# Attention scores as plain fp32 matmuls, softmax sums turned in blocks, and the feed-forward one step closer to its attention step

### What does this kernel compute?

```python
x = x + attn(cond(x, ...), ...)                 # a state-space mixer: 8 batches, 32 heads
q, k, v = (x @ Wq.T, x @ Wk.T, x @ Wv.T)        # 8 query heads, 4 key heads of 32
q, k = rope(rms(q)), rope(rms(k))
scores = einsum("bghtd,bgsd->bghts", q, k_all) / 16
scores = where(allowed, scores, -inf)           # the last 128 positions
o = einsum("bghts,bgsd->bghtd", softmax(scores), v_all)
h = bitlinear(o @ Wo.T, w1)                     # row scaled by 127/max|row|, rounded; w1 rounded to -1, 0, 1
x = x + bitlinear(gelu(h), w2)
```

### What does the change do?

- The scores are computed by one plain fp32 product of keys and queries in place of three fp32r products of parts; the low parts and their subtractions on VectorE go.
- The sums of the probabilities are turned in blocks of 32x32 on VectorE, so that each block's one distinct column is left in 8 columns; the reciprocals are taken of those 128x8 numbers, and turned back in blocks from a broadcast source. `weights_out(n)`, which does this and scales the result, stands at the end of step n and no longer at the start of step n+1.
- The projection is quantised straight from PSUM; ScalarE's copy `ao_sb` goes.
- The unpacking of the turned, quantised input (`input_out`) goes from ScalarE to VectorE, except for the last batch.
- The input transposes and the hidden layer of batch n-1 and the turning of its predecessor's hidden rows are now in step n; the output of batch n-3 stays in step n. The loop has eight steps and a tail written out.
- ScalarE does a gelu of one column after the copies of each step but the first, ahead of the wait for the hidden layer.
- The PSUM banks of the turned hidden rows (now bank 0, bank 4 for the last batch) and of the outputs (half of bank 7, banks 1 to 3 for the last three) change, and the waits with them.

```diff
-        kq_hi = sb("kq_hi", [P, 2, 512], F32R)
-        kq_lo = sb("kq_lo", [P, 2, 512], F32R)
+        kq = sb("kq", [P, 2, 512])
...
-        ao_sb = y_flat[:, 14080:14592].rearrange("p (s n) -> p s n", s=2)
+        tsum = y_flat[:, 14080:14336]
+        rsmall = y_flat[:, 14336:14344]
...
+        def turned_bank(m):
+            return bank[:, 4 if m == B - 1 else 0, :]
+        def output_bank(m):
+            return bank[:, 7, 2 * T:4 * T] if m < B - 3 else bank[:, m - B + 4, 0:DM]
...
+            def high_halves(m):
+                nc.scalar.activation(gqT[:, m % 2, :], turned_bank(m).bitcast(F16), ACT.Identity, bias=magic[:, 2:3]).then_inc(s_gte, 1)
             keys_out(0)
             keys_out(1)
             exps(0)
-            for n in range(B + 3):
-                s = n % 2
+            for n in range(B + 1):
                 if n < B:
-                    probabilities_out(n, 0, 2)
-                if 0 <= n - 2 < B:
-                    act.wait_ge(s_xt, n - 1)
-                    if n >= 4:
-                        act.wait_ge(s_h, n - 3)
-                    nc.scalar.activation(xqT[:, s, :, :].rearrange("p k n -> p (k n)"), bank[:, 7, 0:P].bitcast(F16), ACT.Identity,
-                                         bias=magic[:, 2:3]).then_inc(s_xte, 1)
-                if n < B:
-                    probabilities_out(n, 2, 4)
+                    probabilities_out(n, 0, 4)
+                    if n:
+                        nc.scalar.activation(std[:, 0:1], ones[:, 0:1], ACT.Gelu)
+                else:
+                    act.wait_ge(s_xt, B)
+                    act.wait_ge(s_h, B - 2)
+                    nc.scalar.activation(xqT[:, (B - 1) % 2, :, :].rearrange("p k n -> p (k n)"), bank[:, 7, 0:P].bitcast(F16),
+                                         ACT.Identity, bias=magic[:, 2:3]).then_inc(s_xte, 1)
                 if n + 2 < B:
                     keys_out(n + 2)
-                if 0 <= n - 1 < B:
-                    act.wait_ge(s_ao, n)
-                    if n >= 3:
-                        act.wait_ge(s_xq, n - 2)
-                    nc.scalar.copy(ao_sb[:, 1 - s, :], bank[:, 7, 0:DM]).then_inc(s_aoe, 1)
-                if 0 <= n - 2 < B:
-                    if n >= 4:
-                        act.wait_ge(s_gq, n - 3)
-                    act.wait_ge(s_h, n - 1)
-                    nc.scalar.activation(hid[:, s, :], bank[:, 5:7, :].rearrange("p a n -> p (a n)"),
-                                         ACT.Gelu, scale=back[:, 0, n - 2:n - 1]).then_inc(s_gelu, 1)
+                if n:
+                    m = n - 1
+                    if m >= 2:
+                        act.wait_ge(s_gq, m - 1)
+                    act.wait_ge(s_h, m + 1)
+                    nc.scalar.activation(hid[:, m % 2, :], bank[:, 5:7, :].rearrange("p a n -> p (a n)"),
+                                         ACT.Gelu, scale=back[:, 0, m:m + 1]).then_inc(s_gelu, 1)
                 if n + 1 < B:
                     exps(n + 1)
+            act.wait_ge(s_gt, B - 1)
+            act.wait_ge(s_f, B - 3)
+            high_halves(B - 2)
...
-            def low_keys(n):
-                w = 2 * P if n < 2 else 4 * P
-                dve.wait_ge(s_kte, n + 1)
-                if n >= 2:
-                    dve.wait_ge(s_sc, 4 * n - 4)
-                nc.vector.tensor_tensor(kq_lo[:, n % 2, 0:w], bank[:, 0, 0:w], kq_hi[:, n % 2, 0:w].bitcast(F32),
-                                        ALU.subtract).then_inc(s_klo, 1)
...
-            for n in range(B + 4):
-                s = n % 2
-                if 0 <= n - 1 < B:
-                    m, t = n - 1, 1 - s
-                    dve.wait_ge(s_pv, m + 1)
-                    if m:
-                        dve.wait_ge(s_o, m)
-                    nc.vector.reciprocal(rsum, bank[:, 7, 2 * T:4 * T]).then_inc(s_dve, 1)
-                    dve.wait_ge(s_dve, step.next())
-                    if m >= 2:
-                        dve.wait_ge(s_ao, m - 1)
-                    nc.vector.tensor_tensor(oT[:, t, :, :].rearrange("p e n -> p (e n)"), bank[:, 7, 0:2 * T], rsum,
-                                            ALU.mult).then_inc(s_o, 1)
-                if 0 <= n - 4 < B:
-                    m = n - 4
-                    dve.wait_ge(s_f, m + 1)
-                    if m >= 2:
-                        dve.wait_ge(s_out[s], 16 * (m // 2))
-                    nc.vector.scalar_tensor_tensor(o_out[:, s, :], bank[:, 0, 0:DM], back[:, 1, m:m + 1], x1[:, m, :],
-                                                   ALU.mult, ALU.add).then_inc(s_fin, 1)
+            def weights_out(m):
+                dve.wait_ge(s_pv, m + 1)
+                if m:
+                    dve.wait_ge(s_o, m)
+                nc.vector.transpose(tsum, bank[:, 7, 2 * T:4 * T]).then_inc(s_dve, 1)
+                dve.wait_ge(s_dve, step.next())
+                nc.vector.reciprocal(rsmall, tsum.rearrange("p (c j) -> p c j", j=32)[:, :, 0]).then_inc(s_dve, 1)
+                dve.wait_ge(s_dve, step.next())
+                nc.vector.transpose(rsum.rearrange("p (c j) -> p c j", j=32), rsmall.unsqueeze(2).broadcast_to([P, 2 * T // 32, 32])).then_inc(s_dve, 1)
+                dve.wait_ge(s_dve, step.next())
+                if m >= 2:
+                    dve.wait_ge(s_ao, m - 1)
+                nc.vector.tensor_tensor(oT[:, m % 2, :, :].rearrange("p e n -> p (e n)"), bank[:, 7, 0:2 * T], rsum,
+                                        ALU.mult).then_inc(s_o, 1)
+            def attention_quantised(m):
+                dve.wait_ge(s_ao, m + 1)
+                if m >= 4:
+                    dve.wait_ge(s_xt, m - 3)
+                quantised(bank[:, 7, 0:DM], xq[m % 4], 0, m, s_xq)
+            def hidden_quantised(m):
+                dve.wait_ge(s_gelu, m + 1)
+                if m >= 2:
+                    dve.wait_ge(s_gt, m - 1)
+                quantised(hid[:, m % 2, :], gq[m % 2], 1, m, s_gq)
+            def turned_out(m):
+                dve.wait_ge(s_gt, m + 1)
+                if m >= 2:
+                    dve.wait_ge(s_f, m - 1)
+                nc.vector.tensor_scalar(gqT[:, m % 2, :], turned_bank(m).bitcast(F16), HALF_MAGIC, None, ALU.subtract).then_inc(s_gte, 1)
+            def input_out(m):
+                dve.wait_ge(s_xt, m + 1)
+                if m >= 2:
+                    dve.wait_ge(s_h, m - 1)
+                nc.vector.tensor_scalar(xqT[:, m % 2, :, :].rearrange("p k n -> p (k n)"), bank[:, 7, 0:P].bitcast(F16), HALF_MAGIC,
+                                        None, ALU.subtract).then_inc(s_xte, 1)
+            def finished(m):
+                dve.wait_ge(s_f, m + 1)
+                if m >= 2:
+                    dve.wait_ge(s_out[m % 2], 16 * (m // 2))
+                nc.vector.scalar_tensor_tensor(o_out[:, m % 2, :], output_bank(m), back[:, 1, m:m + 1], x1[:, m, :],
+                                               ALU.mult, ALU.add).then_inc(s_fin, 1)
+            for n in range(B):
+                if n >= 2:
+                    hidden_quantised(n - 2)
+                if n:
+                    attention_quantised(n - 1)
+                if n >= 2:
+                    turned_out(n - 2)
+                if n:
+                    input_out(n - 1)
+                if n >= 3:
+                    finished(n - 3)
                 if n + 1 < B:
                     masked(n + 1)
-                if n + 2 < B:
-                    low_keys(n + 2)
                 if n == 0:
                     rotate_queries(QL + 1)
                 if n == 1:
                     rotate_queries(QL + 2)
                     rotate_queries(QL + 3)
-                if 0 <= n - 1 < B:
-                    dve.wait_ge(s_aoe, n)
-                    if n >= 5:
-                        dve.wait_ge(s_xt, n - 4)
-                    quantised(ao_sb[:, 1 - s, :], xq[(n - 1) % 4], 0, n - 1, s_xq)
-                if 0 <= n - 3 < B:
-                    m, t = n - 3, 1 - s
-                    dve.wait_ge(s_gt, m + 1)
-                    if m >= 2:
-                        dve.wait_ge(s_f, m - 1)
-                    nc.vector.tensor_scalar(gqT[:, t, :], bank[:, 4, :].bitcast(F16), HALF_MAGIC, None, ALU.subtract).then_inc(s_gte, 1)
-                if 0 <= n - 2 < B:
-                    dve.wait_ge(s_gelu, n - 1)
-                    if n >= 4:
-                        dve.wait_ge(s_gt, n - 3)
-                    quantised(hid[:, s, :], gq[s], 1, n - 2, s_gq)
+                weights_out(n)
+            attention_quantised(B - 1)
+            hidden_quantised(B - 2)
+            finished(B - 3)
+            hidden_quantised(B - 1)
+            finished(B - 2)
+            turned_out(B - 1)
+            finished(B - 1)
...
             def scores(n):
                 s = n % 2
-                pe.wait_ge(s_klo, n + 1)
+                pe.wait_ge(s_kte, n + 1)
                 if n == 0:
-                    pe.wait_ge(s_qlo, 2)
+                    pe.wait_ge(s_qte, 2)
```

(145 more changed lines are left out.)

### What does the profiler show before the change?

One profiled execution on the slowest core, in us unless ns is written; L12 is line 12 of the kernel. 1 busy time (PEld: TensorE's weight loads), 2 busy tenths in 40 slices (PEclk: granted clock), 3 DMA queues, 4 the chain that ended last, 5 costly groups with the idle time before them and its releaser, 6 DMA issues.

```text
span 491.8 us, 9713 instructions
## 1 busy us (share of the span) xinstructions
PE 444.0 (90%) x3539; PEld 364.8 (74%) x3546; DVE 355.3 (72%) x707; ACT 241.4 (49%) x452; POOL 133.9 (27%) x146
## 2 busy tenths in 40 slices
PE   5899999999999999999999999999994696887754
PEld 2378879889889789798898898888893564555432
DVE  0877894985977859948958767744748789799656
ACT  1244454454535534534544434332353599899821
POOL 1765622413403303213113001275222761000000
PEclk9999999999999999999999999999998599899979
DMA  7547333323522342333232003511001110000000
GB/s 250 210 91 235 98 109 85 90 84 82 128 75 81 110 101 59 128 85 85 87 85 85 0 1 131 215 33 51 25 12 35 33 44 24 1 20 16 12 11 32
DMA packets 26906, 38.63 MB, mean 79 GB/s; under 512 B 2869, under 2 KB 22841, under 8 KB 26496
## 3 DMA queue, kind: packets, MB, share of 16 engines
q1 hardware_dynamic: 25472, 35.98, 24.3%
q0 software_dynamic: 1408, 2.33, 1.8%
HBM read 36.96 MB, written 2.23 MB: 80 GB/s over the span
## 4 chain that ended last, share of the span: by engine, by line
PE 79%; DVE 10%; DMA 3%; ACT 3%; issue 3%; SPq 1%; POOL 0%; DVEq 0%; POOLq 0%; ACTq 0%
PE bank L1514 11%; PE bank L1433 7%; PE bank L1413 7%; PE bank L1481 6%; PE bank L1415 6%; PE bank L1416 6%; PE bank L1448 4%; PE bank L1462 3%; PE bank L1461 3%; PE bank L1460 3%; PE bank L1449 3%; PE bank L1450 3%; PE bank L1472 3%; DVE y_T L1330 3%; DMA woutT<-in_woutT 2%
## 5 line engine op out<-in xcount | busy, mean ns | idle before, releaser
L957 DVE TENSOR_TENSOR_SCAN dec<-dec,con 128x1024 f32<-128x1024 f32 x32 | 76.1, 2378 | 2.8 <-DMA dec<-dec_scratch 2.8
L640 ACT COPY bcT<-bank 128x512 f32<-128x512 f32 x64 | 37.5, 588 | 49.5 <-PE bank L1416 49.5
L1514 PE MATMUL bank<-woutT,y_T 128*128 128x257 f32 x256 | 58.0, 380 | 0.0
L983 DVE TENSOR_TENSOR gT<-bank,dec 128x512 f32<-128x512 f32 x64 | 40.8, 679 | 21.1 <-PE bank L1433 20.9
L677 ACT ACTIVATE sz<-bank 128x512 f32<-128x512 f32 x32 | 19.1, 598 | 73.8 <-PE bank L1450 70.4
L1413 PE MATMUL bank<-h0hi,wbc_hi 128*128 128x512 f32 x128 | 52.4, 410 | 0.6 <-ACT bcT L640 0.6
L1514 PEld LDWEIGHTS bank<-woutT,y_T 128*128 128x128 f32 x256 | 47.8, 190 | 6.4
L1415 PE MATMUL bank<-h0lo,wbc_hi 128*128 128x512 f32 x128 | 50.1, 392 | 0.0
L1416 PE MATMUL bank<-h0hi,wbc_lo 128*128 128x512 f32 x128 | 49.9, 390 | 0.0
L995 DVE TENSOR_TENSOR ysum<-bank,xd 128x512 f32<-128x512 f32 x32 | 22.1, 689 | 33.9 <-PE bank L1481 24.0
L541 POOL TENSOR_SCALAR woutT<-woutT,gam 128x256 f32<-128x256 f32 x16 | 14.8, 924 | 103.8 <-PE bank L1481 103.8
(11 more groups left out here) (250 smaller groups left out, 1022.3 us busy)
## 6 DMA issues: line engine op xcount, KB each, us to landing
dec<-dec_scratch SPq DMA_DIRECT2D x32, 512.0 KB, 5.1
wbc<-in_wbc SPq DMA_DIRECT2D x8, 512.0 KB, 6.0
wxz<-in_wxz SPq DMA_DIRECT2D x8, 512.0 KB, 3.5
woutT<-in_woutT SPq DMA_DIRECT2D x1, 2080.0 KB, 11.3
nwt<-in_w SPq DMA_DIRECT2D x2, 1024.0 KB, 8.8
x<-in_x SPq DMA_DIRECT2D x2, 512.0 KB, 4.8
newkv_scratch<-kvrow SPq DMA_DIRECT2D x8, 128.0 KB, 1.7
out_x<-y_T SPq DMA_DIRECT2D x8, 128.0 KB, 1.7
```

Of the source, the lines that this page charges most:

```text
L957: nc.vector.tensor_tensor_scan(of, of, eye, 0.0, ALU.mult, ALU.add).then_inc(s_scan, 1)
L1514: last = nc.tensor.matmul(bank[:, 4 + n % 2, 0:DM + 1], y_T[:, c, n * T:(n + 1) * T], woutT[:, c, 0:DM + 1], start=c == 0, stop=c == FT - 1)
```

### How fast was the old version?

| what | value |
|---|---|
| median of 3 runs | 493.95 us (493.32 to 498.51) |
| the profiled execution, its own time | 493.8 us |
| its span in the profile | 491.8 us |
| TensorE matmul busy | 444.0 us, 90% of the span |
| TensorE weight load busy | 364.8 us, 74% |
| VectorE busy | 355.3 us, 72% |
| ScalarE busy | 241.4 us, 49% |
| GpSimd busy | 133.9 us, 27% |
| mean granted TensorE clock | 0.972 of full speed |

### Faster or slower?

The edit saved 2.5% of the run time.

The changed kernel takes 483.19 us (median of 4 runs, 482.45 to 484.24), the kernel before 496.13 us in the runs beside it: a ratio of 0.9752, 95% interval 0.9715 to 0.979.

The account below looks back on a forecast made before the run. The prediction took a ring of work across VectorE, ScalarE and TensorE, no engine alone, as the bound; savings of 3.5, 1.8, 1.5 and 3.9 us made 10.7, less 0.7 for new waits, giving 484 us, between 478 and 490.

Parts of the forecast that it names:

- No engine alone: Last 105 us, eight steps: no engine alone sets the time; of 11.17 us VectorE is busy 10.01, ScalarE 10.35.
- one ring: Each step: a closed chain from reciprocal through projection, gelu, exponentials and weighted sum to the next reciprocal; 11.17 us when steady.
- Steady steps: Five middle steps: less work on ScalarE and VectorE, some TensorE stalls; 11.17 us to 10.4 each, 3.5 us together.
- The last full step: Final full step, 10.80 us with ScalarE busy 6.95: the path through VectorE counts and gets about 1.8 us shorter.
- The tail: End of the kernel: feed-forward lags one step less, hidden and output matmuls move into or beside other work; 3.9 us saved.
- The start: Start of attention: second set of scores, 1.65 us, halves and two low-half subtractions leave the path; 1.5 us saved.
- the feared way: Input transposes wait on late VectorE, holding back probabilities: 2 us lost in seven steps, 498 us; slower by over 1%, 0.05.

### Why was the prediction right, and where it was not?

It said 484 us, between 478 and 490, and faster by over 1%. Measured were 483.19 us, 2.5% under the kernel before. That it came so near is in part luck: one term of its sum had the wrong sign, others were too small, and the errors cancelled.

**The main cause.** The attention part goes in eight steps, one for each batch, and ends in a tail. Two rings of work went round each step of the old kernel side by side. One went through VectorE and TensorE: the reciprocal of the softmax sums, the scaled result, the transposes and matmuls, and the quantising of the hidden rows ahead of the next reciprocal. The other went through ScalarE: the table loads, the gelu, the exponentials, the copies, and the hidden matmul for which the next gelu waits. When VectorE's alone was made 0.6 us shorter, three of four steps compared lost 0.2 us and one 0.6, so mostly the second ring lay right under the first, and a step got much shorter only when both did. The change shortened both. ScalarE lost 0.84 us a step (a copy and an unpacking), and its table load moved ahead of the wait for the hidden matmul; VectorE lost 0.6 us on the way from the weighted sum to the scaled result. Five steady steps fell from 56.30 to 50.20 us, 10.04 each. In the changed kernel ScalarE's two pieces put back cost 6.5 us, the table load put back behind the wait 4.0 us, the reciprocal over all sums put back 4.5 us, and the three products of parts for the scores put back 0.5 us. All four put back cost 14.05 us (497.24 us) beside a sum of 15.5, and leave a kernel no faster than the old one. Of the 11.20 us between the two profiled spans the steady steps give 6.10, the last full step 2.06 and the tail 5.06; the start and the first step take 1.81 back.

**No engine alone.** The prediction began with this, and named one ring: reciprocal, scaled result, projection, copy, gelu, exponentials, transposes, weighted sum. The chain of the old kernel goes that way only once, from 404.58 to 427.78 us, and takes two steps for it. In the four steps behind it goes from the reciprocal by the transposes, the projection, the hidden matmul and the weighted sum to the quantising of the hidden rows, with no gelu and no exponential in it; those lie in the second ring, through ScalarE. So the prediction had the right kind of limit and the wrong members in it. With the block turns alone in the old kernel the time was 493.68 beside 495.08 us, a ratio of 0.9986 (0.996 to 1.0011), because ScalarE's ring took over in most steps and one step at a clock of 0.76 instead of 0.87 took back 0.94 us. In the new one ScalarE is busy 9.66 of the 10.04 us of a step and leads the chain.

**Steady steps.** 10.4 us were forecast, 10.04 measured; the work was sized well (ScalarE 9.7 forecast and 9.66 measured, VectorE 9.0 and 9.17), the stalls were put too high. The five steps gave 6.10 us and not 3.5: 1.8 us of that are the missing stalls, 0.36 a step, and 0.8 come from the old kernel, whose five steps took 11.26 us in the mean, one of them 13.12 at a clock of 0.87, where the forecast had counted 11.1. In the new kernel no steady step lost clock.

**The last full step.** 1.8 us were forecast, without a working, and 2.06 measured. That it goes through VectorE holds: the chain of the changed kernel has there a wait of 1.79 us for the scaled result. With the reciprocal over all sums put back this step took 10.96 us instead of 8.74, but only 0.60 us of that is the reciprocal; 1.42 us came with a lower clock (0.84 over the step), at which the two matmuls behind the wait took 3.31 us instead of 1.89. So of the 2.06 us some 0.6 are the turns', and the rest goes with the order, which was not separated.

**The tail.** 3.9 us forecast, 5.06 measured. With all but the new order put back the tail is 15.94 us where it was 20.12, so 4.18 us go with the new order, in which the feed-forward lags one step less; with the reciprocal over all sums alone put back it is 15.75 instead of 15.06, so 0.69 us belong to the turns. What the prediction did not see is that the old tail had a lower clock: behind 3.52 us in which TensorE was idle, its projection and hidden matmul took 3.76 us, and 1.84 in the step before. By these figures the old tail would have been about 1.9 us shorter without the fall (an estimate), so not all of the 4.18 us is work that left the tail. The clock is 1.00, or 0.99 in one, over the tail of every kernel with the new order and 0.83 in both with the old one.

**The start, the step that failed.** The prediction gave the scores 1.5 us at the start, half of the matmul time and two subtractions. The stretch from the first key transposes to the first weighted sum got 0.54 us longer (12.39 to 12.93). The error was to count calls, 8 for 24, as time: in a steady step the 8 fp32 calls are 16 matmuls and take 1.15 us, the 24 fp32r ones 0.97. At the start, at the lower clock (0.50), the first set took 2.21 us where it had taken 1.69, and the 16 turns of the probabilities behind the second set took 3.82 us where they had taken 3.36, at a clock that rose later (0.52 against 0.56 over the stretch). With the three products of parts put back this stretch was 12.27 us, and the whole time 0.5 us longer, within 0.1%. So the change in the scores, which its description names first, gave nothing by itself. The 0.69 us that it saved VectorE in a step lay in a gap: the step with the parts put back takes the same 10.04 us with VectorE busy 9.68 instead of 9.17.

**What the sum left out.** The first step got 1.27 us longer; it now has a hidden layer and a gelu in it, which is the likely reason. And the feared way, input transposes that wait on a late VectorE and hold back the probabilities, was not there in a steady step: VectorE has quantised the projection at 441.99 us, and the input transposes follow at 442.32, right behind the third transposes of the probabilities. ScalarE does wait 0.33 us a step for those third transposes, but they wait for ScalarE's own first copy to free their bank.

**What stays open.** The steps of the new order with the old parts take 11.66 us at full clock against 11.17 before. Their chain shows the scores behind the low halves of the keys and a wait of 1.19 us for the reciprocal over all sums and the scaled result, and four of the seven steps have a clock of 0.85 to 0.87; how much each part is worth there was not tried. The four parts were put back one at a time, not in pairs. That the ScalarE pieces and the early gelu would have paid in the old order was not tried. What the clock did is read from one profiled execution of each kernel, and no run separates it from the order of the work; beside the runs with one part put back, the kernel before took 493.91 us at a mean clock of 0.976 and 498.1 at 0.966, and the changed kernel had 0.979 to 0.982.

### What carries over to other kernels?

Where two engines are each busy for some nine tenths of a step, ask of each for the ring that goes through it: a saving on one of them alone is worth only the distance to the other ring, here about nothing for 0.6 us on VectorE alone, while the change, which relieves both, gave 2.5% (11.2 us between the profiled spans). A step that is shortened by moving work off one engine is judged by where the work lands: 0.47 us of unpacking on ScalarE became 0.29 us on VectorE, which had the room. Count what a call becomes on the engine (matmuls and passes), not the calls in the source. And before a stretch is credited to the work that left it, compare the granted clock in both kernels: about 1.9 us of the old tail were two matmuls at the lower clock.

### What did the runs show of the hardware that was not expected?

- A plain fp32 product in tiles of 32 rows is no cheaper on TensorE than three fp32r products of parts: 1.15 against 0.97 us for 8 heads of 128x256 in a steady step.
- A 32x32 block turn of 128x256 fp32 takes VectorE 450 ns from PSUM, and 445 ns from a source that is broadcast over 32 columns; a reciprocal of 128x256 takes 1750 to 1758 ns and one of 128x8 204 ns.
- In these traces a table load on ScalarE, 1.28 us, comes at the place of the first function that needs it, but behind that instruction's waits; a gelu of one column, 0.20 us, is enough to have it done while TensorE makes the hidden layer. Without it the step took 10.69 us instead of 10.04 in three of five steady steps.
- The granted clock differed between steps that look alike: in the new order with the old parts TensorE waited 1.20 us behind the scores of one step and went on at half the pace (a projection of 1.71 us instead of 0.88), the step's mean clock 0.87; the next step had a wait of 1.19 us at the same place and kept a clock of 1.00.
